# Feature products in row groups and attended products in column groups of TensorE

## The chip, the cores and the metric

The kernel runs on one NeuronCore of a Trainium2 chip. The metric is the device time of one launch in microseconds. The core's engines work side by side, each on its own queue in program order: TensorE (PE) multiplies matrices, VectorE (DVE), ScalarE (ACT) and GpSimd (POOL) work element by element, and SyncE (SP) starts transfers. They wait for one another by semaphores. TensorE writes to PSUM, 128 rows in 8 banks of 512 f32 columns, and DVE or ACT copies its results from there to SBUF.

## The reference

Input x is 32 batches of 64 rows of 256 features, and so is a context ctx. Two layers stand one behind the other, each an attention over ctx and a feed-forward network, with a residual around each part. The change touches the first attention, which has no softmax but positive features of queries and keys:

```python
q, k, v = heads(layernorm(x) @ Wq.T + bq), heads(ctx @ Wk.T + bk), heads(ctx @ Wv.T + bv)  # 16 heads of 16
q_prime = relu(einsum('bhnd,fd->bhnf', q, Wqf))        # 64 features a head
k_prime = relu(einsum('bhnd,fd->bhnf', k, Wkf)) * mask
kv  = einsum('bhnf,bhne->bhfe', k_prime, v)
qkv = einsum('bhmf,bhfe->bhme', q_prime, kv)
out = qkv / (einsum('bhmf,bhf->bhm', q_prime, k_prime.sum(n)) + 1e-8)
x = x + out @ Wo.T + bo
```

Behind it come a feed-forward network whose weights are rounded to -1, 0, 1 and whose activations are rounded to integers, a softmax attention with rounded operands, and four expert networks.

## The kernel before

The 2048 rows are 16 tiles of 128 rows (two batches of 64 each), worked on two tiles at a time as 8 groups. `front` is the first stage, in which everything up to the queries, keys and values of the softmax attention is made. It is a software pipeline of 10 steps: in one step group l has its first attention, group a = l - 1 its projection, residual and first FFN matmul, and group b = l - 2 its second FFN matmul and the queries of the second attention. Steps 3 to 6 are a loop, the others are written out. The first two steps and the last two lack groups. Each engine has its own `step`, and the order of its lines is the order of its queue; `due` is a wait on a count. `attention_and_experts` is the second stage and follows a barrier.

Features. k0T and q0T hold keys and queries with their 256 features on partitions, in two chunks c of 128, which are 8 heads of 16. `bdk` and `bdq` are 128 rows by 8 x 64 columns, with the 16 x 64 feature weights of each head on the block diagonal and zeros beside them. `key_features` (line 544) multiplies all 128 rows of a chunk of k0T with all 512 columns of `bdk`, one instruction for each of two tiles and two chunks. The query features (line 658) come turned: for each pair of heads j the 128 columns of `bdq` are the weights and 256 rows of queries stream by.

Key-value products (line 555) take the 128 features of a pair of heads over the 128 rows of a tile; `v2` has the values of the two batches in columns of their own, zeros elsewhere, with a column of ones in each head for the sum. `attend` (line 567) multiplies the features of the queries of both batches with the `kv` of both batches, 68 columns a pair of heads; of these each batch needs 34, and ACT's `attended` (line 710) copies them with one instruction for each batch.

PSUM. TURN is bank 0, OUT bank 1, PAIR0 and PAIR1 are banks 2, 3 and 4, 5, HIDDEN is banks 6 and 7, of which 7 is SECOND too. Banks 2 to 5 hold, one after the other in a step, keys and values of both layers, key features, query features, key-value products and attended products, so each must be copied out ahead of the next.

Other lines of the prediction's steps: 494 (turned products of keys, values and queries; the first two products of a step print there), 486 (transposes on TensorE), 612 (second FFN matmul), 502 (output projection and q1's product), 576 (first FFN matmul, `hidden`), 939 (DVE's residual addition of the projection), 879 (DVE's maximum of the hidden values, `hidden_scale`), 730 (ACT's rounding of them, `scaled`), 984 (quantized z, which SP turns by a DMA into zqT for `hidden`), 715 (ACT's copy of the turned context, `context_out`, for which the first product of the next step waits).

Numbers of a f32 matmul: each instruction stands in the trace as two records, with a load of weights ahead of each (PEld).

## Time and profile before

| | |
|---|---|
| time, median of 3 runs | 1065.88 us (1065.67 to 1067.91) |
| the profiled execution | 1066.02 us, span 1064.3 us |
| PE busy | 781.3 us, 73% of the span |
| DVE busy | 886.4 us, 83% |
| ACT busy | 725.4 us, 68% |
| POOL busy | 645.6 us, 61% |

A busy share over the whole span mixes the two stages, so the rows below go by stretch. In a timeline a row is a run of instructions of one line; its time runs to the modelled end of the last, which can lie a little behind the start of the next run. The time in brackets is the engine's idle time ahead of the row, with what ended it. The clock is the granted one as a share of 2.4 GHz.

### The profile page before, as it was taken

The numbers are of one execution on the slowest core, as the hardware profiler recorded it, in microseconds if no ns is written. First come the engines' busy times: TensorE is split into PE (matmuls) and PEld (weight loads), VectorE is DVE, ScalarE is ACT, GpSimd is POOL, SyncE is SP. The second block draws the span as 40 slices with busy tenths as digits, with TensorE's granted clock in tenths as the row PEclk, the third lists the DMA queues.
The fourth block names the chain that finished last, engine by engine and source line by source line (L and its number), as shares of the span: only waits on it lengthen the run. The fifth ranks groups of instructions, "written<-read, shape, count | busy, mean of one in ns | idle before, by whom it ended". The sixth has DMA issues, their size and how long they took to land.

```text
span 1064.3 us, 21371 instructions
## 1 busy us (share of the span) xinstructions
PE 781.3 (73%) x7125; PEld 489.1 (46%) x7125; DVE 886.4 (83%) x1638; ACT 725.4 (68%) x790; POOL 645.6 (61%) x637
## 2 busy tenths in 40 slices
PE   6999889989854466776667667667766667667798
PEld 5877677777733132333333333333333333334697
DVE  4758768767954599999999999999999999998343
ACT  3564445435512399989988998998898998997120
POOL 4313122221211089988988988988898898899200
PEclk9989999989955589889998988998888898998799
DMA  8130343033221766766656656655665665655601
GB/s 272 36 55 11 70 70 63 16 69 65 45 45 20 197 102 120 122 109 121 123 107 118 124 108 116 124 111 114 121 118 107 119 123 107 119 111 109 79 40 40
DMA packets 358214, 102.29 MB, mean 96 GB/s; under 512 B 345606, under 2 KB 356124, under 8 KB 358172
## 3 DMA queue, kind: packets, MB, share of 16 engines
q1 hardware_dynamic: 357968, 101.76, 48.9%
q8 instruction: 21, 0.34, 0.1%
q14 instruction: 21, 0.17, 0.1%
q10 hardware_dynamic: 204, 0.02, 0.0%
HBM read 12.34 MB, written 2.10 MB: 14 GB/s over the span
## 4 chain that ended last, share of the span: by engine, by line
DVE 30%; issue 28%; PE 6%; DVEq 1%; POOL 0%; DMA 0%; SPq 0%; POOLq 0%; ACT 0%
DVE s_score L1595 17%; DVE s_score L1603 11%; PE ps L1283 2%; PE ps L1242 1%; PE ps L1546 1%; PE ps L1293 1%; PE ps L1569 1%; PE ps L1267 0%; DVE qT L1383 0%; DVEq L1593 0%; DMA qT<-x_all 0%; DVE qT L1369 0%; DVE s_stats L1373 0%; POOL s_rstd L1426 0%; DVE s_rz L1610 0%
## 5 line engine op out<-in xcount | busy, mean ns | idle before, releaser
L1642 ACT ACTIVATE s_prob<-s_score,s_bias,sq_tile 128x2048 uint8<-128x2048 f32 x256 | 536.0, 2094 | 61.2 <-POOL s_bias L1660 56.8
L1546 PE MATMUL ps<-kT,v1T 128*128 128x512 bf16 x1024 | 359.7, 440 | 209.9 <-DVE s_score L1603 193.1
L1669 POOL TENSOR_SCALAR s_pT<-v1T 128x2048 bf16<-128x2048 uint8 x256 | 486.0, 1899 | 21.3 <-issue 0.2
L1603 DVE TENSOR_SCALAR_CACHE_REDUCE s_score<-ps,s_smax 128x1024 f32<-128x1024 f32 x256 | 327.6, 1280 | 0.7 <-PE ps L1546 0.7
L1595 DVE TENSOR_SCALAR_CACHE_REDUCE s_score<-ps 128x1024 f32<-128x1024 f32 x256 | 312.1, 1220 | 10.6 <-PE ps L1546 10.5
L1546 PEld LDWEIGHTS ps<-kT,v1T 128*128 128x128 bf16 x1024 | 63.0, 100 | 362.8 <-DVE s_score L1603 344.4
L1569 PEld LDWEIGHTS ps<-w,s_pT 128*128 128x128 bf16 x4096 | 148.0, 99 | 85.3 <-issue 36.2
L1569 PE MATMUL ps<-w,s_pT 128*128 128x16 bf16 x4096 | 145.2, 171 | 4.8 <-POOL s_pT L1669 4.8
L1660 POOL TENSOR_SCALAR s_bias<-s_smax,sq_tile 128x1 f32<-128x1 f32 x256 | 67.7, 265 | 56.5 <-DVE s_score L1603 34.1
L1105 POOL TENSOR_SCALAR f_var_q<-f_mv 128x2 f32<-128x2 f32 x8 | 1.8, 222 | 89.7 <-DVE f_mv L821 89.7
L1140 POOL TENSOR_SCALAR f_k<-f_k 128x512 bf16<-128x512 f32 x8 | 4.9, 618 | 82.0 <-DVE f_k L1004 82.0
L494 PE MATMUL ps<-f_ctxT,early 128*128 128x256 f32 x128 | 40.3, 484 | 16.6 <-ACT f_ctxT L715 16.5
L1642 ACT ACTIVATION_READ_ACCUMULATOR s_prob<-s_score,s_bias,sq_tile 128x1 f32 x256 | 47.8, 187 | 0.0
L494 PEld LDWEIGHTS ps<-f_ctxT,early 128*128 128x128 f32 x128 | 31.0, 248 | 24.5 <-issue 11.1
L1094 POOL TENSOR_SCALAR f_var_a<-f_mv 128x2 f32<-128x2 f32 x8 | 1.8, 224 | 56.1 <-DVE f_mv L821 56.1
L758 ACT COPY f_rT<-ps 128x512 f32<-128x512 f32 x8 | 4.7, 587 | 45.0 <-PE ps L486 45.0
L825 DVE TENSOR_SCALAR f_y<-x_all,f_mv,f_rstd_a 128x256 f32<-128x256 f32 (+1 forms) x16 | 9.1, 609 | 31.0 <-PE ps L486 29.8
L1369 DVE TENSOR_TENSOR qT<-ps,qT 128x1024 f32<-128x1024 f32 (+1 forms) x4 | 4.9, 1225 | 33.6 <-PE ps L1242 24.4
L1423 POOL TENSOR_SCALAR s_veps<-s_mv 128x4 f32<-128x4 f32 x4 | 0.9, 231 | 50.9 <-DVE s_mv L1377 47.5
L1283 PE MATMUL ps<-qT,gu 128*128 128x128 f32 x256 | 31.2, 283 | 0.8 <-ACT qT L1341 0.8
L1283 PEld LDWEIGHTS ps<-qT,gu 128*128 128x128 f32 x256 | 31.0, 200 | 1.4 <-issue 1.1
L555 PEld LDWEIGHTS ps<-f_v,f_kp 128*128 128x128 f32 x256 | 29.8, 192 | 1.1
(162 smaller groups left out, 1087.1 us busy)
## 6 DMA issues: line engine op xcount, KB each, us to landing
v1T<-qT SPq DMA_DIRECT2D x32, 128.0 KB, 2.9
v1T<-s_prob SPq DMA_TRANSPOSE x256, 3.1
ctx<-in_ctx SPq DMA_DIRECT2D x8, 256.0 KB, 3.0
qT<-in_L_ffn_w SPq DMA_DIRECT2D x2, 1024.0 KB, 6.8
gu<-in_L_ffn_gate_up_proj SPq DMA_DIRECT2D x4, 512.0 KB, 5.7
qT<-x_all SPq DMA_DIRECT2D x16, 128.0 KB, 5.6
out<-qT SPq DMA_DIRECT2D x4, 512.0 KB, 2.7
x_all<-in_x SPq DMA_DIRECT2D x1, 1792.0 KB, 12.1
```

The lines of the kernel that those rows point to most:

```text
L494: last = pe.matmul(dst[:, oc * GR:oc * GR + GR], w[:, c, oc * P:oc * P + P], src[:, c, :], start=(c == 0), stop=(c == KC - 1))
L555: last = pe.matmul(bank((PAIR0, PAIR1)[i] + j // 4)[:, n * (j % 4):n * (j % 4) + n], kp[:, i, j * P:j * P + P], v2[:, i, j].rearrange("p b ...
L1242: last = pe.matmul(self.both(self.OUT)[:, D * i:D * i + D], self.oT[:, c, :].rearrange("p (r e) -> p e r", e=E)[:, i, :], self.keep["wp"][ ...
L1283: last = pe.matmul(self.both((self.GATE, self.UP)[part])[:, cols], self.keep["gu"][:, c, e, n:n + P], self.yT[:, c, e * P:e * P + P], star ...
L1293: last = pe.matmul(self.both(self.GATE)[:, D * i:D * i + D], self.inter[:, i, ic, :], self.keep["dn"][:, i, ic, :], start=(ic == 0), stop= ...
L1546: last = pe.matmul(bank((SA[at.k % 2], SB)[half] + n), q_tile[:, at.slot(), at.head() // 2, at.head() % 2, :], keep["kT"][:, at.head() // ...
L1569: last = pe.matmul(bank(O_BANK + v.slot())[:, cols], pT[:, v.k % NV, n, :], keep["v_int"][:, n, cols], start=(n == 0), stop=(n == KB - 1))
L1595: dve.tensor_scalar(score[:, n, 0:HALF], both(SA[at.k % 2]), 1.0, None, ALU.mult, ALU.max, accum_out=smax[:, n, 0:1]).then_inc(max_a, 1)
L1603: dve.tensor_scalar(score[:, n, HALF:ROWS], both(SB), 1.0, smax[:, n, 0:1], ALU.mult, ALU.max, accum_out=smax[:, n, 1:2]).then_inc(max_b, 1)
L1642: act.activation(prob[:, at.k % NP, :], score[:, n, :], ACT.Exp, bias=bias[:, n:n + 1], scale=sq_tile[:, at.slot(), 0, at.head():at.head() ...
L1660: pool.tensor_scalar(bias[:, at.k % NS:at.k % NS + 1], smax[:, at.k % NS, 1:2], sq_tile[:, at.slot(), 1, at.head():at.head() + 1], LN_UNSI ...
L1669: pool.tensor_scalar(pT[:, v.k % NV, :, :].rearrange("p (w j) q -> p w j q", j=2), words[:, v.k % NW, :].bitcast(U8).rearrange("p (w q j) ...
```

## The change

`key_features` splits each product by four row groups of 32 partitions (two heads): 32 rows of k0T are the weights, the 128 columns of `bdk` that belong to these heads stream, and row group r writes bank PAIR0 + r. It is called for both tiles at once, ahead of the output projection. Query features go the same way, 32 rows of `bdq` and of q0T in each of four row groups, one call for each chunk, and write pairs r and r + 4 to bank PAIR0 + r. `attend` makes two products for each pair of heads, one for each batch: 64 columns of query features are the weights, 34 columns of `kv` stream, and the result goes to the 64 PSUM rows of that batch, so that a tile's product fills 272 columns of one bank and ACT copies it with one instruction. PE's waits follow: key features wait for the copies of the first keys and of v1, and `values_and_keys` waits for ACT's copies of the features, which stand behind the copy of the turned attended product on ACT. The q0 product moves ahead of q1's. ACT's context copy moves ahead of the second rounding. DVE keeps its order.

PE in a step with all three groups, from the second FFN matmul on, before:

```order
L612 MATMUL ps<-w,f_hqT 128x256 x16
L502 MATMUL ps<-early,f_yT 128x256 x4
L486 MATMUL ps<-ident,f_y 128x128 x4
L537 MATMUL ps<-early,f_ctxT 128x256 x4
L486 MATMUL ps<-ident,f_z 128x128 x4
L537 MATMUL ps<-early,f_ctxT 128x256 x4
L502 MATMUL ps<-w1q,f_rT 128x256 x4
L494 MATMUL ps<-f_yT,early 128x256 x4
L544 MATMUL ps<-early,f_k0T 128x512 x4
L658 MATMUL ps<-f_q0T,early 128x256 x8
```

and after:

```order
L630 MATMUL ps<-w,f_hqT 128x256 x16
L551 MATMUL ps<-early,f_k0T 128x128 x16
L506 MATMUL ps<-early,f_yT 128x256 x4
L490 MATMUL ps<-ident,f_y 128x128 x4
L541 MATMUL ps<-early,f_ctxT 128x256 x4
L490 MATMUL ps<-ident,f_z 128x128 x4
L541 MATMUL ps<-early,f_ctxT 128x256 x4
L498 MATMUL ps<-f_yT,early 128x256 x4
L506 MATMUL ps<-w1q,f_rT 128x256 x4
L559 MATMUL ps<-f_q0T,early 128x256 x8
```

The feature product of the keys (f_k0T) moved from behind the queries' product (f_yT, 128x256 x4) to ahead of the output projection (w0T lies in `early`, with f_yT as the other operand), and the products of f_yT and f_rT changed places.

ACT at the end of a step in the loop, from the second hidden activation on, before:

```order
L725 ACTIVATE f_h<-ps,f_zs 128x1024
L710 COPY f_on<-ps 64x272 x2
L279 ISA
L730 ACTIVATE f_h<-f_h,f_hs 128x1024
L710 COPY f_on<-ps 64x272 x2
L279 ISA
L730 ACTIVATE f_h<-f_h,f_hs 128x1024
L279 REGISTER_ALU x2
L715 COPY f_ctxT<-ps 128x512
```

and after:

```order
L738 ACTIVATE f_h<-ps,f_zs 128x1024
L722 COPY f_on<-ps 128x272
L280 ISA
L743 ACTIVATE f_h<-f_h,f_hs 128x1024
L722 COPY f_on<-ps 128x272
L280 REGISTER_ALU x2
L728 COPY f_ctxT<-ps 128x512
L280 ISA
L743 ACTIVATE f_h<-f_h,f_hs 128x1024
```

The copies to f_on are one in place of two, and the copy to f_ctxT stands ahead of the second pass over f_h.

```diff
--- before.py
+++ after.py
@@ -54,6 +54,7 @@
 EG = ROWS // ER
 VH = HD + 1
 QK = 64
+QR = 32
 ROUND = 1.5 * 2.0 ** 23
 LN_EPS, RMS_EPS, DEN_EPS = 1e-5, 1e-6, 1e-8
 SYM = 127.0
@@ -141,7 +142,7 @@
         keep["sq_tile"] = sb("sq_tile", [P, 2, 2, NH])
 
         keep["q_in"] = [whole.enter_context(nc.semaphore(name)) for name in ("q_in_even", "q_in_odd")]
-        front(nc, whole, tensors, bank, bank16, both, keep, v1T, qT, x_rows, ctx_rows, L0_ffn_w1, L0_ffn_w2,
+        front(nc, whole, tensors, ps, bank, bank16, both, keep, v1T, qT, x_rows, ctx_rows, L0_ffn_w1, L0_ffn_w2,
               L0_ffn_gamma, L1_xattn_Wq, L1_xattn_bq, L1_xattn_bp)
         keep["wp"] = keep["ctx"]
         keep["gu"], keep["dn"] = sb("gu", [P, KC, E, 2 * EI]), sb("dn", [P, E, IC, D])
@@ -279,7 +280,7 @@
         eng.wait_ge(sem, n)
 
 
-def front(nc, whole, tensors, bank, bank16, both, keep, v1T, qT, x_rows, ctx_rows, w1, w2, gamma, wq1, bq1, bp):
+def front(nc, whole, tensors, ps, bank, bank16, both, keep, v1T, qT, x_rows, ctx_rows, w1, w2, gamma, wq1, bq1, bp):
 
 
 
@@ -409,6 +410,9 @@
         def follows(l):
 
             return l.live and not (isinstance(l.n, int) and l.n + 1 == G)
+
+        def query_pairs(r):
+            return qpT[:, :, :].rearrange("p (c j) r -> p j c r", c=KC)[:, r]
 
         def two_banks(i):
             return both(i).rearrange("p (k r) -> p k r", k=2)[:, :, 0:16 * VH]
@@ -541,8 +545,20 @@
             def key_features(l, i):
 
                 for c in range(KC):
-                    pe.matmul(bank((PAIR0, PAIR1)[i] + c), k0T[:, c, i * P:i * P + P], keep["bdk"][:, :],
-                              start=True, stop=True).then_inc(kp_mm, 1)
+                    for r in range(P // QR):
+                        q = slice(QR * r, QR * r + QR)
+                        n = (KC * i + c) * P
+                        last = pe.matmul(bank(PAIR0 + r)[:, n:n + P], k0T[q, c, i * P:i * P + P],
+                                         keep["bdk"][q, P * r:P * r + P], start=True, stop=True)
+                last.then_inc(kp_mm, 1)
+
+            def query_features(l, c):
+
+                for r in range(P // QR):
+                    q = slice(QR * r, QR * r + QR)
+                    last = pe.matmul(bank(PAIR0 + r)[:, GR * c:GR * c + GR], keep["bdq"][q, P * r:P * r + P],
+                                     q0T[q, c, :], start=True, stop=True)
+                last.then_inc(qp_mm, 1)
 
             def key_values(l, i):
 
@@ -563,10 +579,12 @@
                 due(pe, qp_evac_d, 2 * l.n + 2)
                 due(pe, kv_evac, 2 * (TPG * l.n + i + 1))
                 for j in range(PAIRS):
-                    n = 4 * VH
-                    last = pe.matmul(bank((PAIR0, PAIR1)[i] + j // 4)[:, n * (j % 4):n * (j % 4) + n],
-                                     qpT[:, j, i * P:i * P + P], kv[:, i, j].rearrange("p b e -> p (b e)"),
-                                     start=True, stop=True)
+                    n = 2 * VH
+                    for b in range(2):
+                        r = batch_rows(b)
+                        last = pe.matmul(bank((PAIR0, PAIR1)[i])[r, n * j:n * j + n],
+                                         qpT[:, j, i * P + S * b:i * P + S * b + S], kv[:, i, j, b],
+                                         start=True, stop=True)
                 last.then_inc(on_mm, 1)
 
             def hidden(a, i):
@@ -580,7 +598,7 @@
             def values_turned():
 
                 pe.wait_ge(vq_made, KC)
-                pe.wait_ge(on_evac, 2 * TPG * G)
+                pe.wait_ge(on_evac, TPG * G)
                 for n in range(KB // NB):
                     for i in range(NB):
                         w, j = (NB * n + i) // 2, (NB * n + i) % 2
@@ -594,9 +612,9 @@
                 if l.live:
 
                     due(pe, ctx_evac, l.n + 1)
-                    due(pe, on_evac, 2 * TPG * l.n - 2)
+                    due(pe, on_evac, TPG * l.n - 1)
                     turned_product(bank(PAIR0), w0T[:, WK], ctxT, k0_mm)
-                    due(pe, on_evac, 2 * TPG * l.n - 2)
+                    due(pe, on_evac, TPG * l.n - 1)
                     turned_product(bank(PAIR0 + 1), keep["wkv"][:, :, D:2 * D], ctxT, v1_mm)
                 if a.live:
 
@@ -612,6 +630,13 @@
                             last = pe.matmul(bank(SECOND)[:, D * i:D * i + D], hqT[:, i, c, :], keep["w2T"][:, c, :],
                                              start=(c == 0), stop=(c == FC - 1))
                         last.then_inc(w2_mm, 1)
+                if l.live:
+
+                    due(pe, k0_evac, KC * l.n + KC)
+                    due(pe, v1_evac, KC * l.n + KC)
+                    due(pe, on_evac, TPG * l.n)
+                    for i in range(TPG):
+                        key_features(l, i)
                 if a.live:
 
                     due(pe, o_evac, a.n + 1)
@@ -620,7 +645,7 @@
 
                     due(pe, y_made, TPG * l.n + TPG)
                     turn32(bank(TURN), y, y_turned)
-                    due(pe, on_evac, 2 * TPG * l.n)
+                    due(pe, kp_evac, TPG * l.n + TPG)
                     values_and_keys(l, 0)
                 if b.live:
 
@@ -633,6 +658,10 @@
                 if first(a):
                     weights_turned(2)
                     weights_turned(3)
+                if l.live:
+
+                    due(pe, y_evac, l.n + 1)
+                    turned_product(bank(TURN), w0T[:, WQ], yT, q0_mm)
                 if b.live:
 
                     due(pe, r_evac, b.n + 1)
@@ -640,25 +669,11 @@
                     row_product(bank(SECOND), rT, keep["w1q"], q1_mm)
                 if l.live:
 
-                    due(pe, y_evac, l.n + 1)
-                    turned_product(bank(TURN), w0T[:, WQ], yT, q0_mm)
-                    due(pe, k0_evac, KC * l.n + KC)
-                    due(pe, v1_evac, KC * l.n + KC)
-                    key_features(l, 0)
+                    due(pe, q0_evac, KC * l.n + KC)
                     due(pe, v0_evac, TPG * l.n + TPG)
                     due(pe, k1_evac, TPG * l.n + TPG)
-                    key_features(l, 1)
-                if l.live:
-
-                    due(pe, q0_evac, KC * l.n + KC)
-                    for n in range(PAIRS // 2):
-
-                        due(pe, kp_evac, TPG * l.n + n // 2 + 1)
-                        for j in (2 * n, 2 * n + 1):
-                            last = pe.matmul(bank(PAIR0 + n)[:, GR * (j % 2):GR * (j % 2) + GR],
-                                             keep["bdq"][:, P * (j % 4):P * (j % 4) + P], q0T[:, j // 4, :],
-                                             start=True, stop=True)
-                        last.then_inc(qp_mm, 1)
+                    for c in range(KC):
+                        query_features(l, c)
                 if a.live:
                     due(pe, z_turned, 16 * a.n + 16)
                     if first(a):
@@ -704,10 +719,8 @@
             def attended(l, i):
 
                 due(act, on_mm, TPG * l.n + i + 1)
-                src = two_banks((PAIR0, PAIR1)[i]).rearrange("p k (j b e) -> p k j b e", j=4, b=2)
-                dst = on[:, i].rearrange("p (k j h) e -> p k j (h e)", k=2, h=2)
-                for n in range(2):
-                    act.copy(dst[batch_rows(n)], src[batch_rows(n), :, :, n, :]).then_inc(on_evac, 1)
+                act.copy(on[:, i].rearrange("p h e -> p (h e)"), bank((PAIR0, PAIR1)[i])[:, 0:NH * VH]
+                         ).then_inc(on_evac, 1)
 
             def context_out(n):
                 due(act, vk_mm, TPG * n)
@@ -732,7 +745,7 @@
 
             def step(l, a, b):
                 if l.live:
-                    due(act, kp_mm, KC * TPG * l.n)
+                    due(act, kp_mm, TPG * l.n)
                     due(act, k0_mm, l.n + 1)
                     for c in range(KC):
                         act.activation(k0T[:, c, :], bank(PAIR0)[:, c * GR:c * GR + GR], ACT.Identity,
@@ -746,6 +759,12 @@
                     due(act, o_turned, a.n + 1)
                     act.copy(both_chunks(yT), bank(OUT)).then_inc(o_evac, 1)
                 if l.live:
+                    due(act, kv_mm, TPG * l.n)
+                    due(act, kp_mm, TPG * l.n + TPG)
+                    src = ps[:, PAIR0:PAIR0 + P // QR, :].rearrange("p r (i c f) -> p i r c f", i=TPG, c=KC)
+                    dst = kp[:, :, :].rearrange("p i (c r f) -> p i r c f", c=KC, f=P)
+                    for i in range(TPG):
+                        act.activation(dst[:, i], src[:, i], ACT.Relu).then_inc(kp_evac, 1)
                     due(act, wo_mm, l.n)
                     due(act, y_turned, l.n + 1)
                     act.copy(both_chunks(yT), bank(TURN)).then_inc(y_evac, 1)
@@ -757,25 +776,21 @@
                     due(act, r_turned, b.n + 1)
                     act.copy(both_chunks(rT), bank(HIDDEN)).then_inc(r_evac, 1)
                 if l.live:
-                    due(act, qp_mm, PAIRS // 2 * l.n)
+                    due(act, qp_mm, KC * l.n)
                     due(act, q0_mm, l.n + 1)
                     for c in range(KC):
                         act.activation(q0T[:, c, :], bank(TURN)[:, c * GR:c * GR + GR], ACT.Identity,
                                        bias=keep["bq0"][:, c:c + 1]).then_inc(q0_evac, 1)
-                    due(act, kv_mm, TPG * l.n)
                     for i in range(TPG):
                         due(act, v0_evac, TPG * l.n + i + 1)
                         for n in range(2):
                             act.mul(v2[:, i, :, n, :], v0[:, i, :, :].rearrange("p (j h) e -> p j (h e)", h=2),
                                     own_mask[:, bass.ds(TPG * l.n + i, 1), n:n + 1].rearrange("p a b -> p (a b)")
                                     ).then_inc(v2_made, 1)
-                        due(act, kp_mm, KC * (TPG * l.n + i) + KC)
-                        act.activation(kp[:, i, :], both((PAIR0, PAIR1)[i]), ACT.Relu).then_inc(kp_evac, 1)
-                if l.live:
                     due(act, on_mm, TPG * l.n)
-                    for n in (0, 2):
-                        due(act, qp_mm, PAIRS // 2 * l.n + n + 1)
-                        act.activation(qpT[:, 2 * n:2 * n + 2, :].rearrange("p j r -> p (j r)"), bank(PAIR0 + n),
+                    due(act, qp_mm, KC * l.n + KC)
+                    for r in (0, 2):
+                        act.activation(query_pairs(r), bank(PAIR0 + r).rearrange("p (c r) -> p c r", c=KC),
                                        ACT.Relu).then_inc(qp_evac_a, 1)
                 if a.live:
                     due(act, hq_made, TPG * a.n)
@@ -792,10 +807,10 @@
                     scaled(a, 0)
                 if l.live:
                     attended(l, 1)
+                if follows(l):
+                    context_out(l.n + 1)
                 if a.live:
                     scaled(a, 1)
-                if follows(l):
-                    context_out(l.n + 1)
                 if first(l):
                     weights_out(0)
                     weights_out(1)
@@ -867,9 +882,9 @@
                                   bank(SECOND).rearrange("p (i d) -> p i d", i=TPG),
                                   bc(rows[:, BQ1:BQ1 + 1, :], [P, TPG, D]), ALU.add).then_inc(q1_evac, 1)
 
-            def query_features(l, n):
-                due(dve, qp_mm, PAIRS // 2 * l.n + n + 1)
-                dve.tensor_scalar(qpT[:, 2 * n:2 * n + 2, :].rearrange("p j r -> p (j r)"), bank(PAIR0 + n), 0.0, None,
+            def query_features(l, r):
+                due(dve, qp_mm, KC * l.n + KC)
+                dve.tensor_scalar(query_pairs(r), bank(PAIR0 + r).rearrange("p (c r) -> p c r", c=KC), 0.0, None,
                                   ALU.max).then_inc(qp_evac_d, 1)
 
             def hidden_scale(a, i):
@@ -1056,7 +1071,7 @@
                     weights_rounded(1)
                 if l.live:
 
-                    due(dve, on_evac, 2 * TPG * l.n + 2 * TPG)
+                    due(dve, on_evac, TPG * l.n + TPG)
                     onh = on[:, :, :, :].rearrange("p i h e -> p (i h) e")
                     dve.tensor_scalar(den[:, :], onh[:, :, HD:VH].rearrange("p h e -> p (h e)"), DEN_EPS, None, ALU.add
                                       ).then_inc(den_step, 1)
```

## Rows read from the trace of the kernel before

**Rows 1.** The page's slices of 26.6 us each: PE and DVE, busy tenths.

```profile
PE   6999889989854466776667667667766667667798
DVE  4758768767954599999999999999999999998343
```

**Rows 2.** Busy time by step: stretch, length, engines' busy us, PE clock, DMA.

```profile
41.62:73.87 32.25, 28.82 (x173) 23.73 (x173) 21.70 (x51) 21.40 (x34) 6.62 (x9) 0.98 0.28 46
73.87:111.59 37.72, 34.49 (x185) 28.15 (x185) 27.33 (x63) 17.00 (x30) 9.36 (x12) 0.93 0.25 51
...
183.84:220.74 36.90, 33.42 (x185) 27.43 (x185) 27.02 (x63) 17.00 (x30) 9.38 (x12) 0.94 0.27 53
...
258.57:293.72 35.15, 31.30 (x181) 25.91 (x181) 28.23 (x66) 16.41 (x29) 8.82 (x12) 1.00 0.26 50
293.72:357.63 63.91, 26.75 (x109) 17.50 (x110) 29.12 (x60) 9.87 (x12) 7.09 (x10) 0.56 0.24 43
```

**Rows 3.** Timeline of PE, one step: start us, us, line, operation, records, [wait before].

```profile
183.84 5.40 PE L494 MATMUL ps<-f_ctxT,early 128*128 128x256 f32 x16 [2.54 <-ACT f_ctxT L715]
...
189.52 1.91 PE L612 MATMUL ps<-w,f_hqT 128*128 128x256 bf16 x16
191.27 1.89 PE L502 MATMUL ps<-early,f_yT 128*128 128x256 f32 x8
...
196.26 0.66 PE L486 MATMUL ps<-ident,f_z 128*128 128x128 f32 x4 [0.93 <-DVE f_z L825]
...
201.94 3.60 PE L544 MATMUL ps<-early,f_k0T 128*128 128x512 f32 x8
205.37 3.62 PE L658 MATMUL ps<-f_q0T,early 128*128 128x256 f32 x16
208.82 1.03 PE L576 MATMUL ps<-w,f_zqT 128*128 128x512 bf16 x4
...
214.07 3.69 PE L567 MATMUL ps<-f_kv,f_qpT 128*128 128x68 f32 x32
217.59 0.60 PE L486 MATMUL ps<-ident,ctx 128*128 128x128 f32 x4
```

**Rows 4.** Timeline of ACT at the end of the same step.

```profile
218.04 0.78 ACT L710 COPY f_on<-ps 64x272 f32<-64x272 f32 x2
218.85 1.15 ACT L730 ACTIVATE f_h<-f_h,f_hs 128x1024 f32<-128x1024 f32 x1
220.02 0.59 ACT L715 COPY f_ctxT<-ps 128x512 f32<-128x512 f32 x1
```

**Rows 5.** First products of two other steps, and PE's clock in one us.

```profile
73.87 6.48 PE L494 MATMUL ps<-f_ctxT,early 128*128 128x256 f32 x16 [2.47 <-ACT f_ctxT L715]
...
111.59 3.72 PE L494 MATMUL ps<-f_ctxT,early 128*128 128x256 f32 x16 [2.55 <-ACT f_ctxT L715]
...
220.00:221.00 1.00, 0.26 (x1) 0.27 (x2) 1.00 (x3) 0.59 (x1) 0.00 (x0) 0.50 0.98 183
```

**Rows 6.** Timeline of DVE in the step from 183.84.

```profile
193.68 0.69 DVE L939 TENSOR_TENSOR x_all<-ps,x_all 128x512 f32 x1
...
202.70 0.43 DVE L984 TENSOR_SCALAR f_zq<-f_z 128x512 bf16<-128x512 f32 x1
...
207.30 0.69 DVE L872 TENSOR_SCALAR f_qpT<-ps 128x512 f32<-128x512 f32 x1 [1.77 <-PE ps L658]
...
214.46 1.20 DVE L879 TENSOR_REDUCE f_hs<-f_h 128x1 f32<-128x1024 f32 x1
```

**Rows 7.** The transpose of z: DMA issues, count, us to landing.

```profile
f_zqT<-f_zq SPq DMA_TRANSPOSE x8, 2.4
```

**Rows 8.** The first step: ACT's copy of the values, DVE's first query features.

```profile
19.30 0.84 ACT L742 ACTIVATE v1T<-ps,cols 128x256 f32<-128x256 f32 x2 [1.51 <-PE ps L494]
...
31.35 0.69 DVE L872 TENSOR_SCALAR f_qpT<-ps 128x512 f32<-128x512 f32 x1 [3.97 <-PE ps L658]
```

**Rows 9.** Weight loads of the second stage, from the page's costliest groups.

```profile
L1569 PEld LDWEIGHTS ps<-w,s_pT 128*128 128x128 bf16 x4096 | 148.0, 99 | 85.3 <-issue 36.2
```

## The prediction

> **What bounds the kernel now.** I read the page's slices first, then the busy table by step of the first stage, then the timeline of TensorE (PE) through one step, and last VectorE (DVE) and ScalarE (ACT) in the same step. The slices [rows 1] show two stages: in the first fourteen PE is mostly at 8 or 9 tenths, behind them DVE is at 9 and the change touches nothing. The first stage is cut into steps at the first product of a step [rows 2]. Five of them, from 73.87 to 258.57 us, have all three groups alive: 184.70 us, 36.94 each. In the one from 183.84 PE is busy 33.42 of 36.90 us and DVE 27.02. PE runs its queue almost without a gap [rows 3]: it waits 0.93 us for z, and some 2.5 us ahead of each step's first product for ACT's copy of the turned context [rows 3, 5]. So PE sets the step, but DVE with 27 us is not far behind it, and what PE gives up is a gain only down to where DVE's own chain ends.
>
> These 2.5 us come from ACT's order at the step's end [rows 4]: first copies of the attended product, hidden rounding, second copies (two of 64 rows, 0.78 us), second rounding (1.15 us), and only then the context copy at 220.02. PE's granted clock falls during such a gap (0.50 of full speed from 220 to 221, that is 1.2 of 2.4 GHz), and the key and value products behind it take between 3.72 and 6.48 us [rows 5]; the five of these steps print 6.48, 3.72, twice 5.40, and 6.42. Less the 0.16 us that a group's printed time overlaps the next, the mean is 5.32.
>
> **The change part by part.** Three PE blocks change shape [rows 3]. Key features: 8 records, 201.94 to 205.37, 3.43 us. Query features: 16 records, 205.37 to 208.82, 3.45 us, 216 ns each at 256 columns, so 0.84 ns a column. Attended product: 32 records, 214.07 to 217.59, 3.52 us, 110 ns each; their 68 columns would stream in 57 ns, so what sets these 110 ns is the load of 128 columns of weights ahead of each.
>
> Key features become 16 instructions of 128 columns in four row groups, 32 records. One stream is 107 ns, one load 110 ns. If four groups run wholly side by side, that is 8 in a row: 0.88 us. If loads pass one at a time, it is 32 x 110 ns = 3.52 us, about the price of before. No row shows two row groups at once. The nearest row is the attended product of before, with its 110 ns per record; the two records of an f32 instruction use the same group and must follow each other, and if they also start in program order, the second of one instruction runs beside the first of the next: two at a time, 1.76 us. I take that, half way in steps of two between the ends. Query features are 8 instructions, 16 records: between 0.86 us (four rows of four records) and 3.45 us, and 1.76 us either by loads one at a time (16 x 110) or by two at a time (16 x 216 / 2 = 1.73). The attended product becomes 64 records with half the weight columns: 1.76 us with two column groups side by side and 55 ns a load, 3.52 us with half-length loads one at a time, 7.04 us if a short load costs 110 ns too. I take 1.76.
>
> The order changes as much as the shapes. Key features move ahead of the output projection, so DVE's residual addition, which waits for that projection, is later by their whole price. ACT's two copies of the features (of 1024 elements a row, as the rounding's, so at most 1.15 us each) then lie under the projection and the transpose of y, and the q0 product goes ahead of q1's, which hides q0's copy. The context copy goes ahead of the second rounding. No moved line issues a DMA, and SP's and POOL's queues keep their order. The new loop of a step therefore runs like this:
>
> PE from the step's start to the projection: 5.32 (products, with the clock as before) + 0.44 (transpose, printed 0.60) + 1.75 (second FFN matmul, 189.52 to 191.27) + 1.76 (key features) + 1.73 (projection, printed 1.89) + 0.3 (hand to DVE) = 11.3 us.
>
> DVE from the residual addition to the hidden maximum: 193.68 to 214.46, 20.78 us, less the 1.77 us in which it waits for query features [rows 6] = 19.0 us. That wait goes: query features are now done before DVE gets there.
>
> Then the maximum's chain 1.6 (1.20 and two short operations), rounding 1.15, second attended copy 0.45 (one copy over 128 rows in place of two over 64, 0.78), context copy 0.6, hand-overs 0.25 = 4.05 us.
>
> Together 34.35 us against 36.94: 2.6 us a step, 13 us over five. PE itself has 28.3 us of work in it, so it idles: the transpose of the quantized z is issued when DVE ends it, 9.45 us after the residual addition [rows 6], and lands 2.4 us later [rows 7], at 23.3 us into the step, while PE is ready for the hidden matmul at about 21. Behind that wait stand the key-value and the attended products; they have some 2 us to spare before ACT needs them. Shorter query features and a shorter attended product hence buy nothing more in these steps.
>
> The first step, up to 41.62, has no second FFN matmul to cover copies. Key features wait there for the second value copy (to 20.14, [rows 8]), the value products for two feature copies, query features for q0's copy. In sum: 20.2 + 1.76 + 2.1 + 4.0 (values, with the weight total) + 1.8 (q0) + 1.1 + 1.76 = 32.7, against 31.35, where DVE got its first query features before [rows 8]. DVE is then 1.4 us late with the weights, PE's own end is earlier, and I put the step at 0.5 us gained. The next, from 41.62, is PE's too: it loses 5.1 us of PE work and 1.8 us of ACT's tail, and pays 0.6 us for the value copy, 1.1 for q0's copy and about 1.6 for z's transpose: 3.6 us gained. The last full step, from 258.57, has no context copy behind it; there DVE starts its chain 1.6 us later and loses a wait of the same size: nothing. What follows from 293.72 is a chain of waits at a clock of 0.56 [rows 2] without any of the changed blocks. Sum: 12.9 + 0.5 + 3.6 = 17 us.
>
> A row speaks of one more price: a group of products prints 0.17 us more than the distance to the next (3.62 us from 205.37, with the next at 208.82), the tail that overlaps it. The Trainium skill (TensorEngine Tiling (Array Packing), Key Properties) says that a change of tiling mode drains TensorE. By that rule the tail would stand open at both ends of the key features, 0.34 us in each of eight loops, and the sum would be 14 us in place of 17.
>
> The sum is made against the profiled execution, 1066.02 us (span 1064.3); the median of before is 1065.88, so the two are one. 1066 - 17 = 1049.
>
> **The rivals.** First, the four row groups run fully side by side: key features 0.88, 33.5 us a step, 17.3 us over five; the first two steps give 2.2 and 4.6, the last 0.9: 25 us, 1041. For it: loads and streams of different rows share no row of the array. Against it: two dependent records in every instruction.
>
> Second, loads pass one at a time. Then key features cost 3.52 us, and the loop is 36.1 us, or 35.3 if a gap of only 1.8 us ahead of the products keeps the clock up more often. That gives 4 to 8 us over five steps; the first step loses 1.1, the second gains 1.3, the last loses 1.8: 3 to 7 us in all, 1061. What is left of the gain is ACT's order alone. For it: the 110 ns of every short product in this trace are load, not stream. The Trainium skill (TensorE: Matmul & The Clock Gate, LDWEIGHTS) gives the time of a load by its columns and not by its rows, so that 32 rows cost what 128 do; the trace agrees on the columns (110 ns), and no row shows a load of 32 rows beside another.
>
> Third, slower: loads pass one at a time and cost 110 ns whatever their width. The attended product is then 64 x 110 = 7.04 us. PE's work is 33.42 + 0.09 - 1.69 + 3.52 = 35.3 us a step, plus some 2 us for z's transpose and 1.3 us for the last attended copy and the context copy: 38.7, 1.75 us more than before. Five steps lose 9, the first 1, the second 2, the last 3: 15 us, 1081. It decides from where the step passes 36.94, at 83 ns per attended record. For it: no row shows a load of 64 columns. Against it: 4096 bf16 loads of 128 columns in the second stage keep their port busy for 148.0 us, 36 ns each [rows 9], so 110 ns is no fixed price of a load.
>
> Fourth, PE's lower share of work lets the clock fall in every step, so that products take 6.3 us: 1.0 us a step on the loop, 5 us; this moves the forecast to 1054 and is inside its range.
>
> **How the numbers follow.** Forecast (two at a time, 1044 to 1054) 0.37; fully side by side (1038 to 1044) 0.2; loads one at a time (1057 to 1064) 0.3; the slow short load 0.1; something unlisted 0.03. Predicted: 1049. The range that holds 8 in 10 goes from 1038 to 1065: it leaves the slower case out and little at the fast end. 0.2% is 2.1 us, about what can be told from no change: faster takes the forecast, the first rival and most of the second, 0.77; same the rest of the second, 0.1; slower 0.13.
>
> **What would show it.** Start to start of the key features' block: 0.9, 1.8 or 3.5 us; of the attended block likewise. DVE without the wait for query features, and busy from the residual addition to the hidden maximum. A PE wait of some 2 us for z's transpose that was not there before, and a wait for the context copy that remains, now with the hidden rounding ahead of it held by DVE's maximum. If PE waits for nothing new and the step is under 32 us, the claim that DVE's chain is next is wrong; if the products behind the gap run at 2.4 GHz in every step, my 5.32 is too high by 1.8; if the attended block passes 5.3 us, the change is slower.

## The result: no faster in the median, and a time that follows TensorE's clock

Over 20 executions each the changed kernel takes 1065.62 us in the median (1048.98 to 1077.11), the kernel before 1065.95 (1064.20 to 1069.12). The ratio is 0.9924, 95% interval [0.9904, 0.9943], from the executions within 1.5% of each kernel's fastest, which leaves out 12 of the 20 of the changed one; the medians are of all. The forecast of 1049, and its range up to 1065, were missed. What is new is the spread of 28 us, and on the whole it goes with TensorE's mean granted clock over the execution (the correlation over the 20 is -0.88): 1048.98 us at 0.863, 1057.04 at 0.849, 1065.47 at 0.838, 1077.11 at 0.832. The execution that was profiled took 1068.52 us, span 1066.8, at 0.835.

The page's slices of after, 26.7 us each, against [rows 1] (busy tenths; the last line is PE's granted clock in tenths):

```profile
PE   5988988887853366767667667676766667767798
DVE  4667678678864599999999999999999999997343
PEclk9868768889766688898998988988788897797799
```

PE gave up a tenth in many of the first 14 slices, and the clock reads 6 to 8 in most of them; by step, up to 293.72 us, the kernel before has 0.93 to 1.00 [rows 2].

Busy time by step of after, against [rows 2] (stretch, length, busy us of PE, PEld, DVE, ACT and POOL, then PE's clock, DMA share and GB/s):

```profile
14.49:44.31 29.82, 25.23 (x210) 22.01 (x211) 24.38 (x31) 11.08 (x23) 11.75 (x9) 0.79 0.63 176
44.31:79.18 34.87, 30.02 (x229) 24.98 (x229) 19.00 (x45) 18.91 (x32) 6.62 (x9) 0.74 0.14 29
79.18:116.38 37.20, 33.24 (x240) 27.61 (x241) 27.37 (x61) 16.16 (x29) 9.36 (x12) 0.78 0.27 54
...
191.07:226.54 35.47, 31.29 (x239) 25.75 (x241) 25.80 (x59) 15.87 (x29) 9.41 (x12) 0.84 0.26 51
226.54:258.36 31.82, 25.96 (x240) 21.52 (x241) 26.45 (x62) 15.89 (x29) 9.42 (x12) 1.00 0.25 50
258.36:296.04 37.68, 31.75 (x236) 26.18 (x237) 30.45 (x70) 16.48 (x28) 8.83 (x12) 0.80 0.32 60
296.04:358.92 62.88, 23.99 (x107) 16.03 (x110) 29.35 (x60) 10.25 (x12) 7.16 (x10) 0.64 0.26 45
```

Set beside the forecast, in us:

| stretch | before | forecast | after |
|---|---|---|---|
| first step | 27.77 | 27.3 | 29.82 |
| second | 32.25 | 28.7 | 34.87 |
| five full steps | 184.70 | 171.8 | 179.18 |
| last full step | 35.15 | 35.15 | 37.68 |
| rest of the stage | 63.91 | 63.91 | 62.88 |

The misses are 2.6, 6.2, 7.4, 2.5 and -1.0, together 17.7 of the 19.5 us between 1049 and 1068.52. Every step that came out longer than forecast has a clock of 0.74 to 0.84. The one full step that kept its clock (1.00) took 31.82 us.

PE's timeline in a step that lost the clock (start us, us, line, operation, records, [wait before]), against [rows 3]:

```profile
153.72 5.84 PE L498 MATMUL ps<-f_ctxT,early 128*128 128x256 f32 x16 [0.75 <-ACT f_ctxT L728]
...
159.84 1.91 PE L630 MATMUL ps<-w,f_hqT 128*128 128x256 bf16 x16
161.68 1.17 PE L551 MATMUL ps<-early,f_k0T 32*128 32x128 f32 x32
162.78 1.99 PE L506 MATMUL ps<-early,f_yT 128*128 128x256 f32 x8
...
173.30 1.15 PE L559 MATMUL ps<-f_q0T,early 32*128 32x256 f32 x16
177.12 0.81 PE L594 MATMUL ps<-w,f_zqT 128*128 128x512 bf16 x3 [2.68 <-DMA f_zqT<-f_zq]
177.77 6.23 PE L571 MATMUL ps<-f_v,f_kp 128*128 128x68 f32 x32
183.80 1.91 PE L594 MATMUL ps<-w,f_zqT 128*128 128x512 bf16 x4
185.64 3.63 PE L585 MATMUL ps<-f_kv,f_qpT 128*64 128x34 f32 x64
189.21 1.12 PE L490 MATMUL ps<-ident,ctx 128*128 128x128 f32 x4
191.07 1.22 PE L498 MATMUL ps<-f_ctxT,early 128*128 128x256 f32 x2 [0.75 <-ACT f_ctxT L728]
```

The key features take 1.10 us from start to start (161.68 to 162.78), the query features print 1.15. The wait for z's transpose is there, 2.68 us. Behind it the products take nearly twice what they take in the step that kept the clock:

```profile
226.54 3.72 PE L498 MATMUL ps<-f_ctxT,early 128*128 128x256 f32 x16 [0.91 <-ACT f_ctxT L728]
...
248.00 0.81 PE L594 MATMUL ps<-w,f_zqT 128*128 128x512 bf16 x3 [2.68 <-DMA f_zqT<-f_zq]
248.65 3.68 PE L571 MATMUL ps<-f_v,f_kp 128*128 128x68 f32 x32
252.17 1.03 PE L594 MATMUL ps<-w,f_zqT 128*128 128x512 bf16 x4
253.12 2.06 PE L585 MATMUL ps<-f_kv,f_qpT 128*64 128x34 f32 x64
255.12 0.66 PE L490 MATMUL ps<-ident,ctx 128*128 128x128 f32 x4
258.36 3.72 PE L498 MATMUL ps<-f_ctxT,early 128*128 128x256 f32 x16 [2.59 <-ACT f_ctxT L728]
```

Key-value products 6.23 against 3.68, second hidden matmul 1.91 against 1.03, attended 3.63 against 2.06, context transposes 1.12 against 0.66, first products 5.84 against 3.72: 7.58 us. Of these the gap ahead of the next step's first product takes up 1.84 (2.59 to 0.75); 5.7 us are left, and the steps differ by 37.35 - 31.82 = 5.53.

The clock in single microseconds of the slow step (same columns as the steps above; the clock is the third number from the end):

```profile
176.00:177.00 1.00, 0.00 (x0) 0.11 (x2) 0.97 (x3) 0.00 (x0) 0.00 (x0) 1.00 0.29 57
177.00:178.00 1.00, 0.88 (x6) 0.62 (x7) 0.97 (x3) 0.03 (x1) 0.00 (x0) 1.00 0.00 0
178.00:179.00 1.00, 1.00 (x9) 1.00 (x9) 1.00 (x3) 1.00 (x1) 0.26 (x1) 0.77 0.00 0
179.00:180.00 1.00, 1.00 (x7) 1.00 (x6) 0.84 (x3) 0.09 (x1) 0.92 (x2) 0.50 0.00 0
...
195.00:196.00 1.00, 1.00 (x5) 0.79 (x4) 0.00 (x0) 0.73 (x2) 0.00 (x0) 0.70 0.91 142
```

The clock falls to 0.50, 1.2 of 2.4 GHz, when PE is already at work again, and comes back some 17 us later, in the next step's first products. The steps from 79.18 and 116.38 show the same, with the clock low for about 17 us each. In the kernel before it was those first products that were slow [rows 5], and there the clock was back 3 to 7 us after its fall. In one of its two longest stretches it fell at 219 and came back here:

```profile
226.00:227.00 1.00, 1.00 (x5) 0.83 (x4) 0.00 (x0) 0.00 (x0) 0.00 (x0) 0.87 0.00 0
```

The theory from here on: the row groups do what the quickest rival said, the loop is as worked out, and the gain is lost because the new wait costs PE its clock. The rivals: the new wait itself, or the reordered queue, costs the time; or the groups bring nothing whatever the clock.

### The profile page after: what moved, and what is told of

The parts are those of the page before. It is cut to its first block, busy times and chain, and to the rows that moved or that the text cites. A ratio compares the mean times of both kernels' runs of the same rounds, so it can differ in the third digit from the quotient of the medians.

```text
span 1066.8 us, 22129 instructions
## 1 busy us (share of the span) xinstructions
PE 766.9 (72%) x7479; PEld 484.6 (45%) x7573; DVE 887.2 (83%) x1638; ACT 717.8 (67%) x774; POOL 647.2 (61%) x637
## 4 chain that ended last, share of the span: by engine, by line
DVE 30%; issue 28%; PE 6%; DVEq 1%; DMA 0%; POOL 0%; SPq 0%; POOLq 0%; ACT 0%
DVE s_score L1610 17%; DVE s_score L1618 11%; PE ps L1298 2%; PE ps L1257 1%; PE ps L1561 1%; PE ps L1308 1%; PE ps L1282 0%; PE ps L1584 0%; DVE qT L1398 0%; DVE qT L1384 0%; DVEq L1608 0%; DMA qT<-x_all 0%; DVE s_stats L1388 0%; POOL s_rstd L1441 0%; DVE s_rz L1625 0%
## 5 line engine op out<-in xcount | busy, mean ns | idle before, releaser
L1561 PE MATMUL ps<-kT,v1T 128*128 128x512 bf16 x938 | 343.1, 447 | 214.8 <-DVE s_score L1618 187.1
L1584 PEld LDWEIGHTS ps<-w,s_pT 128*128 128x128 bf16 x4096 | 148.9, 100 | 85.4 <-issue 38.6
L571 PEld LDWEIGHTS ps<-f_v,f_kp 128*128 128x128 f32 x256 | 47.9, 289 | 3.0 <-ACT f_v L787 1.6
L571 PE MATMUL ps<-f_v,f_kp 128*128 128x68 f32 x256 | 47.8, 375 | 1.2 <-ACT f_qpT L793 1.2
L594 PE MATMUL ps<-w,f_zqT 128*128 128x512 bf16 x56 | 22.8, 545 | 23.8 <-DMA f_zqT<-f_zq 19.9
L738 ACT ACTIVATE f_h<-ps,f_zs 128x1024 f32<-128x1024 f32 x16 | 17.8, 1114 | 32.1 <-PE ps L594 32.0
L894 DVE TENSOR_REDUCE f_hs<-f_h 128x1 f32<-128x1024 f32 x16 | 19.4, 1215 | 18.1 <-ACT f_h L738 18.1
L717 ACT COPY f_kv<-ps 64x272 f32<-64x272 f32 x32 | 12.5, 389 | 32.4 <-PE ps L571 32.0
```

The lines of the kernel that those rows point to most:

```text
L571: last = pe.matmul(bank((PAIR0, PAIR1)[i] + j // 4)[:, n * (j % 4):n * (j % 4) + n], kp[:, i, j * P:j * P + P], v2[:, i, j].rearrange("p b ...
L594: last = pe.matmul(bank(HIDDEN + n), zqT[:, i, c, :], keep["w1T"][:, c, 512 * n:512 * n + 512], start=(c == 0), stop=(c == KC - 1))
L894: dve.tensor_reduce(hs[:, AMAX, c], h[:, i, :], AX.X, ALU.max, apply_absolute_value=True).then_inc(hs_step, 1)
L1561: last = pe.matmul(bank((SA[at.k % 2], SB)[half] + n), q_tile[:, at.slot(), at.head() // 2, at.head() % 2, :], keep["kT"][:, at.head() // ...
L1584: last = pe.matmul(bank(O_BANK + v.slot())[:, cols], pT[:, v.k % NV, n, :], keep["v_int"][:, n, cols], start=(n == 0), stop=(n == KB - 1))
```

## The experiments

A "fill" below is a product of the weights of Wq with themselves, into a bank that nothing reads at that point, from operands long in place. It does nothing but keep PE at work:

```python
def fill(b, n):
    for _ in range(n):
        pe.matmul(bank(b)[:, 0:D], w0T[:, WQ, 0, 0:P], w0T[:, WQ, 1, :], start=True, stop=True)
```

**fill_z: six fills ahead of the wait for z.**

```diff
                 if a.live:
-                    due(pe, z_turned, 16 * a.n + 16)
                     if first(a):
                         pe.wait_ge(w_evac, 4)
+                    fill(HIDDEN, 6)
+                    due(pe, z_turned, 16 * a.n + 16)
```

> The changed kernel with six extra f32 products (128x256, results thrown away) ahead of PE's wait for z's transpose, so that PE works through the 2.7 us it waited there. Clock theory: that wait is what drops the granted clock to 1.2 GHz, and the long steps (37.3 us) are long because key-value, hidden and attended products run at half speed behind it. With the wait filled these blocks take 3.5 and 2.0 us again, the step comes near the 31.8 us of the one step that kept its clock, the five full steps take about 160 us in place of 179 to 185, and the total is 1036 to 1046 us with a spread well under the 28 us of the changed kernel. Rival (order theory: the gain is lost in the new chain of waits from key features to the projection to DVE, and the clock only follows): the step stays at 35 to 37 us, since no wait is shorter, and the total is 1058 to 1072.

Measured: 1044.85 us (1041.81 to 1050.17), ratio 0.9820 [0.9778, 0.9861]. PE's timeline in a full step:

```profile
152.78 2.86 PE L534 MATMUL ps<-early 128*128 128x256 f32 x12
155.69 0.81 PE L599 MATMUL ps<-w,f_zqT 128*128 128x512 bf16 x3
156.34 3.68 PE L576 MATMUL ps<-f_v,f_kp 128*128 128x68 f32 x32
...
165.94 6.75 PE L498 MATMUL ps<-f_ctxT,early 128*128 128x256 f32 x16 [2.48 <-ACT f_ctxT L734]
```

The hidden matmul starts 2.91 us behind the first fill (152.78 to 155.69), where the changed kernel waited 2.68: no earlier than without fills. So useful work waits for z as long as it did, and still the kernel is some 20 us quicker: the wait costs nothing, the clock lost in it does. Key-value products now take 3.68 or 3.69 us in every full step, but in some the clock still falls behind the second gap, and the first products take 6.75 as here.

**fill_both and before_fill: the second gap filled too, in both kernels.** In fill_both five fills stand behind the context transposes as well; before_fill is the kernel before with only these five.

```diff
                 if follows(l):
                     context_turned(l.n + 1)
+                    if a.live:
+                        due(pe, x1_made, a.n + 1)
+                    fill(OUT, 5)
```

> As the kernel with the z wait filled, and five more thrown-away f32 products ahead of the next step's first products, where PE waits up to 2.6 us for the context copy. Clock theory: the second gap can drop the clock too (it did in the kernel before), so this is 0 to 5 us faster than the z fill alone, 1034 to 1042 us, with steps of 31.5 to 33 us that vary little; if the end gap is mostly shorter than the fill (2.2 us), it costs up to 1 us a step. Order theory: 1058 to 1072, no gain.

> The kernel before with five thrown-away f32 products in its own gap of 2.5 us ahead of each step's first products. Clock theory: those products take 3.55 us in every step in place of 5.32 on average, 1.8 us a step in four of five steps, 6 to 9 us in all: 1057 to 1060. If the clock does not follow from PE's idle time: no change, 1066, or 1 to 3 us slower where the fill is longer than the gap.

Measured: fill_both 1043.65 us (1042.23 to 1046.65), ratio 0.9803 [0.9775, 0.9831]; before_fill 1060.37 (1059.20 to 1061.38), 0.9949 [0.9931, 0.9967]. Busy time of one full step, first fill_both, then before_fill:

```profile
169.79:202.26 32.47, 31.07 (x261) 25.53 (x263) 26.75 (x62) 15.95 (x29) 9.40 (x12) 1.00 0.31 61
```

```profile
181.67:216.89 35.22, 33.84 (x193) 28.04 (x195) 27.04 (x63) 17.02 (x30) 9.42 (x12) 1.00 0.28 56
```

Both keep a clock of 1.00 in all five full steps, which take 32.58 us on average (71.80 to 234.72) and 35.18 (76.12 to 252.03). The medians lie 1.65 and 0.37 us above the ranges expected of them. So with the clock out of play the change is worth 2.6 us a step and 1060.37 - 1043.65 = 16.7 us in all, each kernel with what its fills cost it: fill_both's steps are 0.76 us longer than the one of 31.82 that kept its clock without fills. The first two steps and the last full step of fill_both take 27.93, 29.07 and 35.28 us, against 27.3, 28.7 and 35.15 in the forecast. In the first two some of that is fill: in the first step the five fills run from 39.67 to 41.84 with nothing else to wait for. fill_z, which has none there, takes 25.77 and 27.96, so the first step was put 1.5 us too long.

**kv_first: the key-value products moved ahead of the wait, no fills.** The hidden matmul, which needs z, goes behind both key-value products on PE and ACT, and DVE's two copies of query features go ahead of the maximum of the keys.

```diff
+                if l.live:
+                    key_values(l, 0)
+                    key_values(l, 1)
                 if a.live:
                     due(pe, z_turned, 16 * a.n + 16)
...
                     hidden(a, 0)
-                if l.live:
-                    key_values(l, 0)
-                    key_values(l, 1)
```

> The changed kernel with real work in the z wait: DVE copies both of its shares of the query features right behind the quantized z, and the key-value products of PE and their copies on ACT go ahead of the first hidden matmul. PE's gap then is some 1.3 us (from the query features' end to DVE's first copy) in place of 2.7. Clock theory: a gap of that size drops the clock rarely, steps of 31.5 to 33 us, total 1034 to 1045. Order theory: PE's work moves ahead of a wait, but DVE's chain and the projection set the step: 1056 to 1068.

Measured: 1061.58 us (1053.02 to 1066.23), 0.9956 [0.9930, 0.9983], a miss. PE's timeline, and then SP's, of a full step:

```profile
188.48 1.05 PE L630 MATMUL ps<-w,f_hqT 128*128 128x256 bf16 x8 [2.09 <-DMA f_hqT<-f_hq]
...
204.52 3.76 PE L571 MATMUL ps<-f_v,f_kp 128*128 128x68 f32 x32 [0.98 <-DVE f_qpT L887]
```

```profile
213.77 2.61 SPq L445 DMA_TRANSPOSE kT<-f_k  x2
216.42 2.72 SPq L445 DMA_TRANSPOSE qT<-f_qn  x2
219.24 2.67 SPq L445 DMA_TRANSPOSE f_hqT<-f_hq  x2
```

The clock holds over the key-value products of all five full steps (3.76 us), as meant, though two of the five lose it in the first products (6.65 and 6.68 us). But DVE's earlier copies delay the rounded keys, SP turns keys, queries and hidden values in that order, one behind the other, and the second FFN matmul waits 2.1 us for the last. The full steps take 34.3 us on average, and the three with a clock of 1.00 take 34.1, so here it is a wait that costs the time. One wait was traded for another, at the far end of a queue that I had not looked at.

**fill_h_first: fill_both with SP turning the hidden values ahead of keys and queries.**

```diff
+                if 0 <= a < G:
+                    for i in range(TPG):
+                        ...
+                        turned(hqT[:, i, :, :].bitcast(U16), hq[:, i, :], h_turned[i])
                 if l < G:
                     sp.wait_ge(k3_made, l + 1)
```

> The kernel with both waits filled, with SP turning the quantized hidden values ahead of the keys and queries (they stood behind both before, on one queue). Theory: with the clock held, the second FFN matmul's wait for these (0.3 to 1.3 us a step) comes from the 5.3 us that the four transposes ahead of them hold SP's queue; it goes, and steps come to 31.5 to 32.3 us: 1037 to 1041. Rival: the hidden integers themselves are late (DVE), so the order on SP changes nothing: 1042 to 1046.

Measured: 1043.32 us (1041.68 to 1043.96), 0.9793 [0.9777, 0.9810]. The full steps go down to 32.04 us, 0.54 less than fill_both, but in the profiled execution the first step lost its clock (0.79) and took 32.56 us in place of 27.93. The total is the same as that of fill_both within the runs' spread: it lies where the rival put it, though the steps are shorter, as the theory had it.

**full_rows: the new order and the new attended product, but feature products over all 128 rows.**

```diff
-                        q = slice(QR * r, QR * r + QR)
                         n = (KC * i + c) * P
-                        last = pe.matmul(bank(PAIR0 + r)[:, n:n + P], k0T[q, c, i * P:i * P + P],
-                                         keep["bdk"][q, P * r:P * r + P], start=True, stop=True)
+                        last = pe.matmul(bank(PAIR0 + r)[:, n:n + P], k0T[:, c, i * P:i * P + P],
+                                         keep["bdk"][:, P * r:P * r + P], start=True, stop=True)
```

and likewise in the query features.

> The changed kernel with its order, its column groups and its copies, but the feature products over all 128 rows: the same 16 and 8 instructions to the same places, without row groups. Loop of the prediction: key features cost about 3.5 us in place of 1.1 and stand on the loop, so a step at full clock is some 2.4 us longer than with row groups, near 34.9. Clock theory: with 4.8 us more work PE hardly waits for z any more (under 0.7 us in place of 2.7), the clock holds through key-value and attended products, and the kernel is as fast as the changed one or faster, 1053 to 1062, with a small spread. Rival (the clock is not what the row groups cost): slower than the changed kernel by 2.4 us in each of eight steps, 1073 to 1085.

Measured: 1067.42 us (1064.67 to 1069.71), 1.0018 [1.0001, 1.0036], between the two expectations. PE's timeline:

```profile
156.51 3.74 PE L550 MATMUL ps<-early,f_k0T 128*128 128x128 f32 x32
...
170.41 3.62 PE L557 MATMUL ps<-f_q0T,early 128*128 128x256 f32 x16
174.11 1.04 PE L592 MATMUL ps<-w,f_zqT 128*128 128x512 bf16 x4
174.98 3.75 PE L569 MATMUL ps<-f_v,f_kp 128*128 128x68 f32 x32
```

The same 32 records take 3.57 us over 128 rows and 1.10 over 32 in four groups, so the gain of the blocks is the groups' alone. Here PE comes to z late enough to wait hardly at all, and the clock holds over the key-value products; three of the five full steps still have slow first products (5.16 to 6.64 us). The full steps average 35.62 us, after's 35.84: all of the 5 us a step that the groups take from PE went into the wait and the clock.

**fill_double_kf: fill_both with the block of key features issued twice.**

```diff
+                    for i in range(TPG):
+                        key_features(l, i, False)
                     for i in range(TPG):
                         key_features(l, i)
```

> The kernel with both waits filled, with the key features' block issued twice in a row to the same places. Theory: key features stand on the loop with their whole price, so each of eight steps is longer by one block. If the switch from 128 rows to row groups and back costs something of its own, the second block costs less than the first: 0.88 us where the first takes 1.10, block 1.98 us, 7 us slower in all, 1050 to 1052. If there is no such cost: 1.10 us more, block 2.20 us, 9 us slower, 1052 to 1054. If they are hidden: 1042 to 1045.

Measured: 1052.37 us (1048.33 to 1055.86), 0.9885 [0.9849, 0.9920]. PE's timeline:

```profile
145.56 1.05 PE L636 MATMUL ps<-w,f_hqT 128*128 128x256 bf16 x8 [0.19 <-DMA f_hqT<-f_hq]
146.54 2.07 PE L556 MATMUL ps<-early,f_k0T 32*128 32x128 f32 x64
148.54 1.99 PE L506 MATMUL ps<-early,f_yT 128*128 128x256 f32 x8
```

Two blocks take 2.00 us, one 1.10: the second adds 0.90, close to the 0.88 of four groups fully side by side. The other 0.20 us of a block, and some 0.1 ahead of it (0.98 us from the matmul's start at 145.56, which without an overlap of 0.17 would be 0.88), are paid once a pass. A full step grows by 0.87 us (33.45 against 32.58), so this block stands on the loop at its whole price. The total alone would also fit a second block at the full price, of which 1052 to 1054 was expected; it is the block's 2.00 us that tells the two apart.

**fill_old_attend, fill_start and start_old_attend: the column groups by themselves.** fill_old_attend is fill_both with the attended product and its copies as before the change. fill_start is fill_h_first with 19 more fills in the four waits of the first step. start_old_attend is that with the old attended product.

```diff
-                    n = 2 * VH
-                    for b in range(2):
-                        r = batch_rows(b)
-                        last = pe.matmul(bank((PAIR0, PAIR1)[i])[r, n * j:n * j + n], ...
+                    n = 4 * VH
+                    last = pe.matmul(bank((PAIR0, PAIR1)[i] + j // 4)[:, n * (j % 4):n * (j % 4) + n],
+                                     qpT[:, j, i * P:i * P + P], kv[:, i, j].rearrange("p b e -> p (b e)"), ...
```

> The kernel with both waits filled, but with the attended product and its copies as before (68 columns a pair, two copies of 64 rows a tile). Theory of the prediction: the attended product has 2 us to spare ahead of ACT's rounding, so its 1.5 us are worth nothing; only the second copies, 0.4 us a step, stand on the loop: 0 to 4 us slower than both fills, 1043 to 1048. Rival: the end of PE's queue sets the step, so the column groups are worth 1.5 to 2.3 us a step: 1053 to 1060.

> fill_h_first with thrown-away products also in the four waits of the first step (ahead of the key features, of the values of the first context tile, of the query features and of the key-values: 4, 6, 4 and 5 products of about 0.23 us into a bank that nothing else uses there). In the profiled execution of fill_h_first the clock was lost at 32 us and the first step took 32.56 us; in that of fill_both it was kept and the step took 27.93. Theory (what the change gains or loses is decided by whether TensorE's waits cost it the clock): first step about 28 us in every execution, median 1037 to 1041. Rival (the first step is hidden behind other work, or the fills delay what they stand ahead of): no change, 1042 to 1044.

> fill_start with the attended product and its copies as they were before the change (32 products of 128 columns and 68, four copies), same chip. Theory (the column groups make the two attended products 1.6 us shorter, but in a full step ScalarE's gelu and copies hide it; in the first step nothing hides it): 1.5 to 3 us above fill_start. Rival (the 8 us by which the timed runs of fill_old_attend lay above those of fill_both are the price of the old form): 7 to 9 us above fill_start.

Measured: fill_old_attend 1051.37 us (1045.69 to 1053.92), 0.9879 [0.9861, 0.9897]; fill_start 1042.19 (1040.62 to 1043.60), 0.9777 [0.9755, 0.9799]; start_old_attend 1046.38 (1046.09 to 1048.80), 0.9820 [0.9798, 0.9841]. On one chip, then, the old form costs 4.2 us, between the two expectations. In the profiled executions it costs 0.47 us in each full step (32.53 against 32.06) and 1.3 and 1.4 in the first two, counted from the end of the first products (25.84 against 27.16, then 29.07 against 30.46), since PE, with the fills, has nothing to spare there. These 5.1 us are 1.1 more than the spans of the two profiled executions differ by; where those 1.1 are given back stays open. In fill_old_attend's profiled execution, the quickest of its four, the full steps are as long as in fill_both (32.54); what made its other runs 5 to 8 us longer is not in a trace and stays open. fill_start missed its own aim: the first step keeps its clock and still takes 31.09 us, since the fills last longer than the waits. It is the quickest kernel run here, by 1.1 us, which is within its runs' spread.

## Why the prediction was wrong

**What held.** PE set the step before: before_fill takes 1.76 us from the first products (5.32 to 3.56), and the step falls by as much (36.94 to 35.18). The groups are quicker than the value taken: 1.10 us for key features and 1.15 printed for query features, where 1.76 was taken for each; the mechanism is that of the first rival (0.88, with 0.2 to 0.3 for the passage from one shape to the other). The attended product takes 2.00 us for 1.76. DVE's wait for query features is gone; in the step that kept its clock DVE goes from the residual addition to the maximum in 18.95 us, for 19.0:

```profile
235.82 0.69 DVE L954 TENSOR_TENSOR x_all<-ps,x_all 128x512 f32 x1 [0.98 <-PE ps L506]
...
254.77 1.21 DVE L894 TENSOR_REDUCE f_hs<-f_h 128x1 f32<-128x1024 f32 x1
```

From there to the next first product are 3.59 us, for 4.05. With the clock at 1.00 the loop of 34.35 us loses 1.76 on the products (5.32 to 3.56, the printed 3.72 less 0.16 of overlap) and 0.66 on the key features, 31.9 in all; the step measures 31.82. That it fits so well is partly luck: ahead of the residual addition the step takes 9.28 us where 8.88 are left of the 11.3, and the 0.46 at the end makes up for it. The wait for z came, of 2.68 us where some 2 were written. Two sums are slightly off in the prediction, and nothing hangs on them: z's landing adds up to 23.15 us, not 23.3, and the third rival's step to 38.6, not 38.7.

**The step that failed** is the sentence behind that wait: that the key-value and attended products behind it "have some 2 us to spare". The spare time was there (the gap of 2.59 us in the step that kept its clock), but it was counted at full clock. Three of the five full steps pay for the new wait with a clock of 0.50 from the key-value products on: in the step from 153.72 these are 5.46 us more for them, the second hidden matmul, the attended product and the context transposes, which uses up the gap, and 2.12 for the first products behind. PE then sets the step again, at 37.2 to 37.35 us, of which it is busy 33.3 and waits some 4. In a fourth, from 191.07, the first products and the key-value products are slow and the clock is back for the attended product: 35.47 us. The prediction had read in [rows 5] what a gap of 2.5 us does to the products behind it, and moved an equal gap ahead of more than twice as much work without asking the same of it.

**The same step in the other stretches.** The 3.6 us of the second step and the "nothing" of the last full step were worked out without the clock; where fills hold it (fill_both) they come out at 29.07, of which part is fill (27.96 in fill_z), and 35.28, and in the changed kernel both steps stand at a clock of 0.74 and 0.80 and are 6.2 and 2.5 us longer than forecast. The first step meets the three new waits that were named (1.02, 1.46 and 0.93 us ahead of key features, values and query features) and one of 1.18 ahead of the key-value products, and behind this the clock is lost as well (5.14 us for these products, against 3.76 in fill_z behind the same waits).

**The rivals.** The first had the right mechanism and, with 1041, the wrong time for the kernel as it is. The fourth had the right cause, and a price for the products alone (1.0 us a step over the 34.35); with the work behind z's wait the three slow steps lie 3.0 over it, although the key features are 0.66 shorter than in that sum. The second fell by the 1.10 us of the block, the third by the 2.00 us of the attended product, 31 ns a record.

The Trainium skill (TensorE: Matmul & The Clock Gate, The mechanism) says that a load of weights for another row group goes ahead beside a running product; the 32 records in 0.90 us agree, and it was the better guide here than the rule on loads by columns that the second rival was weighed with. Its other rule, that a change of tiling mode drains TensorE (TensorEngine Tiling (Array Packing), Key Properties), was given 0.34 us a loop in the prediction; fill_double_kf shows 0.2 to 0.3 that is paid once a pass, which fits, though no run shows that it is the drain.

That the 16.7 us between before_fill and fill_both are close to the 17 of the forecast is chance: the forecast had the slow products in both kernels and key features at 1.76 us.

What stays open: why one full step in five kept its clock through the same wait of 2.68 us, why another had it back after 6 us and three only after 17, where the kernel before needed 3 to 7. That the 28 us between executions come from such differences is what their mean clocks suggest; only one of the 20 has a trace.

## What to carry to other kernels

Where a change takes work from TensorE and leaves a wait in its place, price all the work behind that wait at half the clock, and do not stop where the trace of before shows the clock come back: that took 3 to 7 us before the change and up to 17 after it; "has time to spare" holds only if it holds at that price. To learn what a change is worth without the clock, fill the gaps of both kernels with products that nobody reads and compare: here that gave 16.7 us where the plain comparison of medians gave none. Before moving work ahead of a wait, follow each later result to its place in the DMA queue.

## What the runs showed of the hardware

- Records of 128 f32 columns and 32 rows in four row groups pass at 28 ns each (32 in 0.90 us) against 112 ns over 128 rows (32 in 3.57); two column groups of 64 columns pass 64 records in 2.00 us. A pass through the row groups costs 0.2 to 0.3 us beyond its records.
- A TensorE wait of 2.68 to 2.72 us was followed by about 17 us at 1.2 GHz in three full steps, by about 6 in a fourth and by none in a fifth of the same execution, although TensorE was busy all the time from the wait's end to the context transposes.
- Thrown-away products made both kernels quicker: by 5.6 us (1065.95 to 1060.37) the kernel before, by some 22 us (1065.62 to 1043.65) the changed one.
